# A graph network kernel whose transposed edge matrix is made and stored in another stage

**Profiler page.** One profiled execution on the slowest core, in us unless ns is written; L12 is line 12 of the kernel. 1 busy time (PEld: TensorE's weight loads), 2 busy tenths in 40 slices (PEclk: granted clock), 3 DMA queues, 4 the chain that ended last, 5 costly groups with the idle time before them and its releaser, 6 DMA issues. The chain is left out here.

```text
span 3528.7 us, 43546 instructions
## 1 busy us (share of the span) xinstructions
PE 2835.5 (80%) x8778; PEld 1564.7 (44%) x8778; DVE 1609.7 (46%) x5005; ACT 1009.8 (29%) x2889; POOL 1295.0 (37%) x1396
## 2 busy tenths in 40 slices
PE   5679999935676766899999989998899977677663
PEld 5454444413333334445544554454555643333331
DVE  4269999984676667000110020003321254455556
ACT  0156666615666665000210030003311140000002
POOL 0347777736777773100010000000000006777773
PEclk9989999967776667999999999999999986666766
DMA  1335555524333331533333323340333303333332
GB/s 62 91 95 160 166 167 167 163 72 130 106 106 106 106 106 49 191 130 123 108 129 126 124 96 134 123 131 3 121 123 106 121 23 101 104 105 105 104 105 83
DMA packets 283602, 394.53 MB, mean 112 GB/s; under 512 B 50641, under 2 KB 198715, under 8 KB 283067
## 3 DMA queue, kind: packets, MB, share of 16 engines
q1 hardware_dynamic: 195632, 252.35, 21.7%
q0 software_dynamic: 58176, 119.09, 12.6%
q10 hardware_dynamic: 29640, 21.33, 1.9%
HBM read 296.59 MB, written 96.02 MB: 111 GB/s over the span
## 5 line engine op out<-in xcount | busy, mean ns | idle before, releaser
L503 POOL DMA_INDIRECT gathered_sums<-node_table,src_of_use x440 | 417.9, 950 | 1274.2 <-PEq L509 1140.4
L1098 PE MATMUL dense<-adj_tiles,acc 128*128 128x512 f32 (+1 forms) x2100 | 811.2, 548 | 7.5 <-DMA adj_tiles<-adjacency 7.5
L1098 PEld LDWEIGHTS dense<-adj_tiles,acc 128*128 128x128 f32 x2100 | 399.5, 190 | 414.0 <-issue 288.5
L515 PE MATMUL total_g<-gathered_sums,select_sums 128*128 128x256 f32 x880 | 389.6, 565 | 171.6 <-DVE select_sums L523 86.6
L976 PE MATMUL adj<-pick_lo,pick_hi 128*128 128x200 f32 x1632 | 468.8, 372 | 55.0 <-ACT pick_hi L961 10.9
L1654 PE MATMUL total<-gathered,select 128*128 128x260 f32 x880 | 371.2, 545 | 166.1 <-DVE gathered L1669 79.8
L1631 POOL DMA_INDIRECT gathered<-z_table,src_of_use x440 | 419.1, 952 | 191.2 <-issue 87.8
L1005 POOL DMA_INDIRECT big<-src_scores,big x416 | 393.6, 946 | 166.3 <-issue 125.9
L1188 DVE COPY xT<-dense 128x512 f32<-128x512 f32 (+1 forms) x42 | 26.4, 628 | 857.5 <-PE dense L1104 857.5
L1615 ACT ACTIVATE gathered<-gathered,xT 128x65 f32<-128x65 f32 x1320 | 361.9, 339 | 185.8 <-DMA gathered<-z_table,src_of_use 182.3
L976 PEld LDWEIGHTS adj<-pick_lo,pick_hi 128*128 128x128 f32 x1632 | 248.1, 190 | 276.1 <-issue 254.2
(11 more groups left out here) (271 smaller groups left out, 2192.3 us busy)
## 6 DMA issues: line engine op xcount, KB each, us to landing
adj_tiles<-adjacency SPq DMA_DIRECT2D x60, 1280.0 KB
adjacency<-run SPq DMA_DIRECT2D x612, 100.0 KB
adj_tiles<-adjacency SPq DMA_DIRECT2D x45, 960.0 KB
rows_of_matrix<-adjacency SPq DMA_DIRECT2D x20, 1280.0 KB
adjacency<-run ACTq DMA_DIRECT2D x204, 100.0 KB
rows_of_matrix<-adjacency SPq DMA_DIRECT2D x15, 960.0 KB
gathered<-z_table,src_of_use POOLq DMA_INDIRECT x440, 2.8
gathered_sums<-node_table,src_of_use POOLq DMA_INDIRECT x440, 2.7
```

Of the source, the lines that this page charges most:

```text
L503: pool.indirect_dma_start(gathered[:, u % RING, 0:D], None, node_d, bass.IndirectOffsetOnAxis(ap=src_of_use[:, u:u + 1], axis=0)).then_inc ...
L515: nc.tensor.matmul(total[r % SUMS][:, 0:D], select[:, r, :], gathered[:, r, 0:D], start=True, stop=True).then_inc(s_sum, 1)
L1098: last = nc.tensor.matmul(sums[(j % 2) * KC + f][:, 0:n], acc[:, t, f * P:(f + 1) * P], a_buf[:, k % ABUF, t % TSET, 0:n], start=t == 0, s ...
```

**Old kernel.**

| what | before |
|---|---|
| time, median of 3 (lowest to highest) | 3528.56 us (3526.67 to 3528.78) |
| the profiled execution | 3530.41 us, its span 3528.7 us |
| TensorE matmul busy in the span | 2835.5 us (80%) |
| VectorE, ScalarE, GpSimd busy | 1609.7, 1009.8, 1295.0 us |
| mean rate of the DMA engines | 112 GB/s |
| attention, first to last scaling on ScalarE | 821.7 to 1365.7 us |
| `matrix_sums`, first transpose to last product's start | 2514.5 to 2858.3 us |

**Task.**

```python
x = _layernorm(x + _L0_gnn_ref(x, L0_gnn_W, L0_gnn_attn, src, dst), axis=-1)
x = _layernorm(x + _L1_gnn_ref(x, edge_index, edge_weight, ...), axis=-1)
x = _layernorm(x + _L2_gnn_ref(x, src, dst, edge_weight, L2_gnn_W, L2_gnn_b), axis=-1)
x = _layernorm(x + _L3_gnn_ref(x, edge_attr_8, L3_gnn_W, L3_gnn_b, edge_index), axis=-1)
```

```python
alpha = ex / jnp.maximum(den[edge_dst], 1e-09)
msg = alpha[:, None] * z[edge_src]
outs.append(jax.ops.segment_sum(msg, edge_dst, num_segments=N))
...
# L2
x = inputs @ W
msgs = edge_vals[:, None] * x[edge_src]
x = jax.ops.segment_sum(msgs, edge_dst, num_segments=N)
```

**Patch.** The transposes and the PSUM copies leave `matrix_sums` and go into `attention`, spread evenly among its 440 uses. There SyncE loads the rows of the matrix (the same 41 MB, three buffers), TensorE transposes a unit into the two PSUM banks that the shares had used before, ScalarE alone copies it to SBUF (four buffers), and SyncE stores it into a new matrix `turned_matrix` in device memory (41 MB more written). `matrix_sums` loads tiles of `turned_matrix` and multiplies. In the attention the loops of ScalarE and TensorE are unrolled, with constants in the waits; in `matrix_sums` the transposes back of the results get a second PSUM bank, and ScalarE copies them instead of VectorE.

```diff
-    sb, big, acc, ident, adj_d = (v[n] for n in ("sb", "big", "acc", "ident", "adj_d"))
-    adj = adj_d[0:NWIN * P, :].rearrange("(t p h) l -> p t (h l)", p=P, h=WHI)
-    TSET, ABUF, TBUF, BACK = 5, 5, 4, (4, 8, 12, 16)
+    sb, big, acc, ident, turned_d = (v[n] for n in ("sb", "big", "acc", "ident", "turned_d"))
+    matrix = turned_d.rearrange("(t p) n -> p t n", p=P)
+    TSET, ABUF, BACK = 5, 5, (4, 8, 12, 16)
...
-        a_buf = sb("rows_of_matrix", [P, ABUF, NCOL // P, TSET * P], F32, own)
-        across = sb("turned_matrix", [P, TBUF, NCOL], F32, own)
+            (s_load, s_read, s_out, s_back, s_rows, *s_matrix), block):
+        a_buf = sb("tiles_of_matrix", [P, ABUF, TSET, NCOL], F32, own)
         out = sb("sums_by_feature", [P, 2, KC, NCOL], F32, own)
-        turned = [own.enter_context(nc.psum_tensor(f"matrix_turned{i}", [P, NCOL], F32)) for i in range(3)]
         sums = [own.enter_context(nc.psum_tensor(f"matrix_sums{i}", [P, NCOL], F32)) for i in range(2 * KC)]
-        back = own.enter_context(nc.psum_tensor("back", [P, D], F32))
+        back = [own.enter_context(nc.psum_tensor(f"back{i}", [P, D], F32)) for i in range(2)]
...
                     if k >= ABUF:
-                        sp.wait_ge(s_turned, (k - ABUF + 1) * TSET)
-                    sp.dma_start(a_buf[:, k % ABUF, 0:n // P, :],
-                                 adj[:, c // P:(c + n) // P, i * TSET * P:(i + 1) * TSET * P]).then_inc(s_adj[k % ABUF], 16)
+                        sp.wait_ge(s_read, k - ABUF + 1)
+                    sp.dma_start(a_buf[:, k % ABUF, :, 0:n],
+                                 matrix[:, i * TSET:(i + 1) * TSET, c:c + n]).then_inc(s_matrix[k % ABUF], 16)
...
-            def turn(m):
-
-                j, s = units[m]
-                k = m // TSET
-                if s % TSET == 0:
-                    pe.wait_ge(s_adj[k % ABUF], 16 * (k // ABUF + 1))
-                if m >= 3:
-                    pe.wait_ge(s_moved[(m - 3) % 2], (m - 3) // 2 + 1)
-                for i in range(CHUNKS[j][1] // P):
-                    last = nc.tensor.transpose(turned[m % 3][:, i * P:(i + 1) * P],
-                                               a_buf[:, k % ABUF, i, s % TSET * P:(s % TSET + 1) * P], ident[:, :])
-                last.then_inc(s_turned, 1)
-
-            def products(m):
-
-                j, s = units[m]
-                n = CHUNKS[j][1]
-                pe.wait_ge(s_moved[m % 2], m // 2 + 1)
-                if s == 0 and j >= 2:
-                    pe.wait_ge(s_out, (j - 1) * KC)
-                for f in range(KC):
-                    last = nc.tensor.matmul(sums[j % 2 * KC + f][:, 0:n], big[:, s, f * P:(f + 1) * P], across[:, m % TBUF, 0:n],
-                                            start=s == 0, stop=s == NT - 1)
-                last.then_inc(s_read, 1)
-
             def turn_back(j, i):
                 c, n = CHUNKS[j]
                 t = c // P + i
                 pe.wait_ge(s_out, (j + 1) * KC)
-                if t:
-                    pe.wait_ge(s_rows, t)
+                if t >= 2:
+                    pe.wait_ge(s_rows, t - 1)
                 for f in range(KC):
-                    last = nc.tensor.transpose(back[:, f * P:(f + 1) * P], out[:, j % 2, f, i * P:(i + 1) * P], ident[:, :])
+                    last = nc.tensor.transpose(back[t % 2][:, f * P:(f + 1) * P], out[:, j % 2, f, i * P:(i + 1) * P], ident[:, :])
                 last.then_inc(s_back, 1)
 
-            turn(0)
-            for m in range(M):
-                if m + 1 < M:
-                    turn(m + 1)
-                products(m)
-                j, s = units[m]
-                if j and s in BACK[:CHUNKS[j - 1][1] // P]:
-                    turn_back(j - 1, BACK.index(s))
+            for j, (c, n) in enumerate(CHUNKS):
+                for s in range(NT):
+                    k = j * SETS + s // TSET
+                    if s % TSET == 0:
+                        pe.wait_ge(s_matrix[k % ABUF], 16 * (k // ABUF + 1))
+                    if s == 0 and j >= 2:
+                        pe.wait_ge(s_out, (j - 1) * KC)
+                    for f in range(KC):
+                        last = nc.tensor.matmul(sums[j % 2 * KC + f][:, 0:n], big[:, s, f * P:(f + 1) * P],
+                                                a_buf[:, k % ABUF, s % TSET, 0:n], start=s == 0, stop=s == NT - 1)
+                    if s % TSET == TSET - 1:
+                        last.then_inc(s_read, 1)
+                    if j and s in BACK[:CHUNKS[j - 1][1] // P]:
+                        turn_back(j - 1, BACK.index(s))
             for i in range(CHUNKS[-1][1] // P):
                 turn_back(len(CHUNKS) - 1, i)
 
-        def move(engine, copy, m):
-
-            n = CHUNKS[units[m][0]][1]
-            engine.wait_ge(s_turned, m + 1)
-            if m >= TBUF:
-                engine.wait_ge(s_read, m - TBUF + 1)
-            copy(across[:, m % TBUF, 0:n], turned[m % 3][:, 0:n]).then_inc(s_moved[m % 2], 1)
-
...
+            for j, (c, n) in enumerate(CHUNKS):
+                dve.wait_ge(s_read, (j + 1) * SETS)
                 if j >= 2:
                     dve.wait_ge(s_back, CHUNKS[j - 1][0] // P)
                 for f in range(KC):
                     nc.vector.tensor_copy(out[:, j % 2, f, 0:n], sums[j % 2 * KC + f][:, 0:n]).then_inc(s_out, 1)
 
-            def row(j, i):
-
-                t = CHUNKS[j][0] // P + i
-                dve.wait_ge(s_back, t + 1)
-                nc.vector.tensor_copy(acc[:, t, 0:D], back[:, :]).then_inc(s_rows, 1)
...
+        @block.scalar
+        def _(act):
+            for t in range(NT):
+                act.wait_ge(s_back, t + 1)
+                nc.scalar.copy(acc[:, t, 0:D], back[t % 2][:, :]).then_inc(s_rows, 1)
...
+    adj = v["adj_d"][0:NWIN * P, :].rearrange("(t p h) l -> p t (h l)", p=P, h=WHI)
+    TSET, ABUF, TBUF = 5, 3, 4
+    SETS = NT // TSET
+    units = [(j, i) for j in range(len(CHUNKS)) for i in range(NT)]
+    M = len(units)
+    turns_after = [[m for m in range(M) if m * TUSES // M == u] for u in range(TUSES)]
...
+        a_buf = sb("rows_to_turn", [P, ABUF, NCOL // P, TSET * P], F32, ps)
+        across = sb("turned_rows", [P, TBUF, NCOL], F32, ps)
...
+            def rows_in(k):
+
+                c, n = CHUNKS[k // SETS]
+                i = k % SETS
+                sp.dma_start(a_buf[:, k % ABUF, 0:n // P, :],
+                             adj[:, c // P:(c + n) // P, i * TSET * P:(i + 1) * TSET * P]).then_inc(s_rows[k % ABUF], 16)
+
+            for k in range(ABUF):
+                rows_in(k)
+            for m, (j, i) in enumerate(units):
+                c, n = CHUNKS[j]
+                sp.wait_ge(s_moved, m + 1)
+                sp.dma_start(turned_d[i * P:(i + 1) * P, c:c + n], across[:, m % TBUF, 0:n]).then_inc(s_kept[m % TBUF], 16)
+                if m % TSET == TSET - 1 and m // TSET + ABUF < M // TSET:
+                    rows_in(m // TSET + ABUF)
             sp.wait_ge(s_share, 16)
...
-            def scale(it, r):
-
-                act.wait_ge(s_gath[r], it * 16 + 16)
+            def scale(u):
+
+                act.wait_ge(s_gath[u % RING], u // RING * 16 + 16)
                 for q in range(BY_ACT_HEADS):
-                    ins = nc.scalar.activation(slot(r, q), slot(r, q), ACT.Copy, scale=share[:, q, bass.ds(it * RING + r, 1)])
+                    ins = nc.scalar.activation(slot(u % RING, q), slot(u % RING, q), ACT.Copy, scale=share[:, q, u:u + 1])
                 ins.then_inc(s_scaled2, 1)
+
+            def move(m):
+
+                n = CHUNKS[units[m][0]][1]
+                act.wait_ge(s_turned, m + 1)
+                if m >= TBUF:
+                    act.wait_ge(s_kept[m % TBUF], 16 * (m // TBUF))
+                nc.scalar.copy(across[:, m % TBUF, 0:n], spread[m % 2][:, 0:n]).then_inc(s_moved, 1)
 
             for h in range(0, H, 2):
                 act.wait_ge(s_spread, h // 2 + 1)
                 nc.scalar.activation(share[:, h, :], spread[0][:, 0:TUSES], ACT.Copy).then_inc(s_ready, 1)
             act.wait_ge(s_ready, H // 2)
             act.wait_ge(s_ready1, H // 2)
-            with act.Fori(0, TITER) as it:
-                for r in range(RING):
-                    scale(it, r)
+            for u in range(TUSES + 2):
+                if u < TUSES:
+                    scale(u)
+                if u >= 2:
+                    for m in turns_after[u - 2]:
+                        move(m)
 
         @block.gpsimd
         def _(pool):
@@ -1645,14 +1631,31 @@
                 last.then_inc((s_spread, s_spread1)[h % 2], 1)
...
-            with pe.Fori(0, TITER) as it:
-                for r in range(RING):
-                    pe.wait_ge(s_scaled, it * RING + (r + 1))
-                    pe.wait_ge(s_scaled2, it * RING + (r + 1))
-                    pe.wait_ge(s_select, it * RING + (r + 1))
-                    pe.wait_ge(s_added, it * RING + (r + 1))
```

(78 more changed lines are left out.)

**Outcome.** The edit saved 1.8% of the run time.

The changed kernel took 3465.28 us (median of 4, 3464.26 to 3468.86); the kernel before, beside it, 3528.67 us (median of 4). The ratio is 0.9821 with a 95% interval of 0.9804 to 0.9838: faster by 63 us. One of 21 executions of the kernel before, in a slow state at a granted clock of 0.63, took 4228.84 us, and no median here counts it. The profiled executions have spans of 3464.4 and 3528.7 us, 64.3 us apart.

The account below looks back on a forecast made before the run. TensorE was taken to bound the third layer's sum, GpSimd the attention. From 3528.6 us, minus 69 for the sum, plus 6 for last store and waits, plus 3 for collisions, gives about 3468 us, range 3453 to 3512.

Parts of the forecast that it names:

- The size of the saving: In the third layer's sum: 337.5 us before, 268.8 after without the transposes, taking 69 us off this stage.
- The sum's loads stay hidden: In the third layer's sum: 41 MB load in about 270 us, DMA share near 0.46, which five buffers should hide.
- The attention's room: In the attention: GpSimd sets 1.25 us per use; TensorE at most 1.15, ScalarE's copies 0.22 of 0.43 free; both fit.
- The DMA share: In the attention: 0.39 before, plus 0.44 for reading and writing the matrix, 0.83 in all; called the tight one.
- The way to slower that was named: In the attention: crowded gathers or waiting copies stretch a use to 1.45 us, adding 88 us, 3548 us; chance of slower 0.10.
- The cost of hosting: In the attention: 6 us for the last store and waits plus 3 us for collisions.
- the ring: In the attention: the ring of 20 gathers covers longer landings; no time given.

**Why the prediction was right.**

The forecast was 3468 us, from 69 us off the third layer's sum and 9 us onto the attention; measured were 3465.28 us. The saving was met to 0.1 us; the terms of the hosting were not.

**The main cause.** The third layer's sum was TensorE's own stage (busy 350.9 of 360 us at a granted clock of 0.99), and 625 transposes stood in its stream of products. Without them its stretch from TensorE's first work to the last product fell from 343.8 to 274.7 us, 69.1 us. With those transposes put back alone, into PSUM banks that nobody reads and with no copy, the kernel took 3535.0 us in place of 3465.3, and the stretch was 343.2 us. With the whole old sum put back, copies through ScalarE and VectorE included, it took 3534.6 us. So it was TensorE's time, and not the way of the tiles through PSUM, ScalarE and VectorE. With the sum's transposes left out and the attention as before, the kernel took 3461.8 us in place of 3529.7, so the saving doesn't come from the attention either.

**The size of the saving: right.** It was read from the period between two units in the timeline (1.62 us at 384 columns, of which 0.33 lie between the transposes' start and the products'), not from the records' durations. That matters: a transpose's record lasts 273 ns, and 625 of them would be 171 us; in the stream one costs 69.1 / 625 = 0.11 us, since it overlaps its neighbours. "TensorE: Matmul & The Clock Gate" of the Trainium skill, Part 4: PE-mode transpose, gives about 275 ns for a transpose of 128x128 in one kernel's context, next to a figure for bf16. The trace, here of float32, agrees with that as the length of a record (273 ns), and shows that it isn't the cost in a pipelined stream.

That it was met to 0.1 us is in part chance. The two stretches were forecast at 337.5 and 268.8 us, and each came out about 6 us longer. Most of that is the transposes back of the results, which the forecast left out: 22 pairs of them before the last product, 0.21 us each, about 4.6 us. They stand in both kernels and cancel in the difference. The measured 69.1 us also hold 1.8 us from the first transpose to the first product before, which the unit's period doesn't have.

**The sum's loads stay hidden: right.** The forecast was a DMA share of 0.46 with five buffers to cover it. The share was 0.43 from 2520 to 2795 us, and TensorE waited for a load once, for the first.

**The attention's room: right, each engine by its own margin.** GpSimd, with 0.95 us per gather and 0.30 between two, sets a use's 1.25 us; it did so after, too. TensorE was put at 1.15 of the 1.25 us and used less (71.4 of 100 us, or 0.89 per use): the forecast kept the products at their time under a clock of 0.70 and took the transposes at half clock, and the granted clock rose from 0.70 to 0.86 in the same window, so the one-hot products ran faster (466 ns a record in place of 545). ScalarE's busy time rose by 11 in 100 us, or 0.14 us per use in place of the 0.22 forecast; its scalings run closer together and overlap more (busy 338.8 us in place of 361.9), for they now wait 34 us for gathers in the attention's body where they waited 180.

**The DMA share: right.** Forecast were 0.83, from the share of the reads before and an equal term for the writes; measured were 0.79 as the mean of 860 to 1360 us. With a second store of all tiles the share went to 1.00 over 200 us, and in the execution traced, the fastest of four, the gathers' stretch was 567.2 us, as long as with one store (567.8). The way to slower that was named, uses stretching to 1.45 us by crowding and a time of 3548 us, didn't come even there: the four executions took 3467 to 3477 us.

**The cost of hosting: its two terms were mis-sized, and partly made up for each other.** Forecast were 9 us, 6 for the last store and waits and 3 for collisions; the trace has 6.6 us, and the changed attention beside the old sum cost 4.8 us (1.8 to 8.5). Most of what the forecast missed of the total is this. Collisions took 4.5 us, all at one place: the load of the edge attributes landed late beside the first matrix rows and held up the first uses while the ring of 20 gathers was full. With the rows' first loads issued after that landing, GpSimd's stall fell from 17.1 to 12.0 us and the gathers' stretch from 567.8 to 562.5 us; the kernel's median fell by 2.5 us, which the intervals don't tell from none. The end took 2.1 us, not 6: the last store goes out at 1370.4 us, 0.3 us after the last product's start at 1370.15, and between that product and ScalarE's next instruction pass 4.45 us in place of 2.84. For the 530 us between, the gathers kept their pace, as the forecast expected of the ring: in the run with the rows held back a gather landed after 4.3 us at the median, in the kernel before after 2.8 us.

**Not in the forecast:** the sum stage now waits 1.2 us longer for its first load, and gains 1.1 us at its end, where the results are turned back with two PSUM banks and ScalarE's copies; they cancel. Neither was tried alone.

**What to carry to other kernels.**

Work moved off the engine that set one stage was worth its whole time there, and was nearly free in a stage that another engine set, since each of the host's engines, the DMA engines too, had room for its own part. Size what leaves by the period in the timeline, not by count times duration. Where a stage starts with a short load that everything waits for, let large new loads wait until it has landed; here that took 5 us off the stall in the trace.

**What the runs showed of the hardware.**

- Full DMA engines did not slow GpSimd's gathers in the one execution traced: at shares of 1.00 and 1.01 and 362 and 361 GB/s they went out at 80 and 81 in 100 us, and an issue took 946 ns at the median, against 947 at a share of 0.39.
- Added transposes didn't hold TensorE's clock down. With 1.42 of them per use the granted clock in the attention was 0.84 (860 to 1360 us) and 0.71 without; with the loops unrolled and no transposes it was 0.72. In the sum with transposes it was 0.99. Part 4 of the same page of the Trainium skill, "TensorE: Matmul & The Clock Gate", says that the full clock does not engage for transposes, and that they do not count as busy in the same way. Here, where they alternate with products, the runs show no such effect. No run had transposes alone.
